# Three attention stages of an eight-core network kernel: the order of their matmuls, their banks and their output pieces

## The chip, the cores and the metric

The kernel runs on the 8 cores of one Trainium2 chip. Each core executes the same program on its own rows and writes its own part of the output; the cores exchange nothing. The metric is the device time of the slowest core in microseconds (us): 1711.39 us is the median of three runs of the kernel before (1709.65 to 1715.33).

A core has five engines that run their own instruction streams and wait for each other by semaphores: TensorE (PE) multiplies matrices and writes into PSUM, which has eight banks; VectorE (DVE) and ScalarE (ACT) read PSUM and compute by element; GpSimd (POOL) works on SBUF; SyncE (SP) starts most transfers. PEld is the loading of weights into TensorE.

## The reference

Four layers are computed one after the other; each is `x = x + attention(norm(x)) * silu(ffn(norm(x)))`. The change touches the attention of two of them.

Layer L1, attention in chunks of 64 tokens, 16 heads of width 64:

```python
scores = jnp.einsum('bhgqd,bhgkd->bhgqk', qb, kb) * scale
attn = jax.nn.softmax(scores, axis=-1)
ob = jnp.einsum('bhgqk,bhgkd->bhgqd', attn, vb)
```

Layer L3 has a global attention (16 heads of width 8, rotary positions, 1024 keys), and as its other branch a network of six layers, each with a local attention (window of 32 queries that sees 64 keys, 16 heads of width 64) and a gated feed-forward:

```python
for i in range(DEPTH):
    x = attn_layer(shift_tokens(x), Wqkv[i], q_scale[i], k_scale[i], Wo[i]) + x
    x = ffn_layer(shift_tokens(x), ln_g[i], ln_b[i], W1[i], b1[i], W2[i], b2[i]) + x
```

## The kernel before

Every engine's program is written out by hand: what stands in a row on an engine is executed in that order, and an instruction that waits holds back all that stand behind it. No scheduler is involved. All matmuls are in float32; the compiler turns one such `matmul` into two passes, and one `transpose` into one.

**Chunk attention** (`chunks_and_experts`, from L1073) walks over 8 tiles of 128 tokens. Between its steps (`turn` L1089, `scores` L1080, `weigh` L1096, `back`, `project`) TensorE computes 31 blocks of expert weights, five for each tile (`expert`, with `up` and `down`), so that tile 7 has none left. `scores` and `weigh` are 32 matmuls of a 64 by 64 part of the array each. A part is given by the half of the input partitions (`half`) and the half of the output partitions (`j`). The loops run over `j`, then `pair`, then `half`: two parts alternate, sixteen pairs of matmuls long, and then the other two.

**Local attention alone** (`window_attention`, L523) is run for the first two of the six layers with 4 tiles of 128 tokens. A tile passes `scores` (TensorE), `first` (DVE: scale out of the bank), the mask (POOL), `shift` (DVE: maximum and subtraction), `exp` (ACT), `turn` (TensorE: transposes of the weights), `keep_turned` (ACT), `weigh` (TensorE), `divide` (DVE), `back` (transposes), `copy_back` (ACT), and `output` multiplies it by the output weights. Banks 0 to 3 hold scores of two tiles, 4 and 5 what is turned, 6 and 7 what is weighed and turned back. `weigh(i)` therefore waits for `copy_back(i-1)`.

**Local beside global attention** (`window_and_rope`, L1968) is run for the other four layers, with 3 local tiles and 8 units of the global attention (`Rope`, from L1748; a unit is 128 queries of one group's head, u = 0 to 7). A global unit passes `scores` (L1865; banks 4 and 5), `greatest` (DVE, L1895), `exponent` (ACT, L1914), two halves of `turn` (L1873; banks 6 and 7), `high_half` (ACT), `low_half` (DVE), `weigh` (L1882; bank 7), `finish` (DVE) and `divide` (ACT). `scores(u+1)` overwrites what `exponent(u)` reads. With each unit stands one step of a local tile: turned with unit 3i, weighed with 3i+1, turned back with 3i+2.

Each stage ends with `store`, which adds the output to the residual, and a barrier.

## Time and profile before

| | |
|---|---|
| median of three runs | 1711.39 us |
| the profiled execution | 1728.63 us |
| its span, on core 5 | 1726.8 us |
| mean granted TensorE clock of core 5 | 0.861 of full |
| TensorE matmul busy | 1449.9 us (84%) |
| VectorE busy | 1010.9 us (59%) |
| ScalarE busy | 773.9 us (45%) |
| GpSimd busy | 231.2 us (13%) |

The profile is one execution, read on the slowest of its cores. The span goes from the first to the last instruction; the execution's own time is 1.8 us more. The stages follow each other, so what a stage loses or gains goes into the time in full. Times of day in the rows are us from the start of the span. A row of the timeline may join several instructions (x64); its duration then goes from the start of the first to the modelled end of the last, so it overlaps the next by a little. In brackets stands how long the engine sat idle before it, and what ended that.

### The profile page before, as it was taken

To read this page: it belongs to the slowest core of one execution; us is meant where nothing else is said; L and a number is where in the kernel's file an instruction comes from. 1 tells how busy PE (TensorE), PEld (TensorE's weight loads), DVE (VectorE), ACT (ScalarE), POOL (GpSimd) and SP (SyncE) were. 2 spreads that over 40 slices of the span, in tenths; PEclk is the share of its full clock that TensorE was granted. 3 is DMA by queue.
4 is the path that set the end of the run, shared out by engine and by line. 5 is a ranking of instruction groups with operands and counts; after the bars stand their busy time and mean duration, and the time that the engine had idled before them with its cause. 6 is when DMAs were issued, how large, how long until landed. Compare 5 with 4: busy or idle time off the path is not lost. (4 is left out here: it accounts for less than half of the span.)

```text
span 1726.8 us, 31504 instructions; the slowest of 8 cores (1680.5 to 1726.8 us)
## 1 busy us (share of the span) xinstructions
PE 1449.9 (84%) x12506; PEld 832.5 (48%) x12506; DVE 1010.9 (59%) x1511; ACT 773.9 (45%) x1367; POOL 231.2 (13%) x217
## 2 busy tenths in 40 slices
PE   7999899579999999999758668678778788878775
PEld 3445499545555555555423343444354355355354
DVE  4824566346666556666667735735666664675674
ACT  4434355226655556555425225224344343344343
POOL 0001102300000000000002302302211310310310
PEclk9989999769999999999868587567798677699788
DMA  7002145110000000000304304202302300400500
GB/s 233 1 1 58 32 127 171 37 52 17 13 17 12 12 18 13 13 1 1 120 0 97 88 14 107 79 14 56 102 2 61 110 2 21 116 36 17 136 2 17
DMA packets 48734, 87.46 MB, mean 51 GB/s; under 512 B 10112, under 2 KB 29328, under 8 KB 47184
## 3 DMA queue, kind: packets, MB, share of 16 engines
q1 hardware_dynamic: 45536, 76.14, 16.1%
q0 software_dynamic: 2224, 8.03, 1.6%
q8 instruction: 106, 1.74, 0.4%
q10 hardware_dynamic: 832, 1.26, 0.2%
q14 instruction: 36, 0.29, 0.1%
HBM read 47.91 MB, written 5.24 MB: 31 GB/s over the span
## 5 line engine op out<-in xcount | busy, mean ns | idle before, releaser
L1642 DVE TENSOR_REDUCE l2a_top<-banks 128x1 f32<-128x1024 f32 x128 | 156.8, 1225 | 160.7 <-PE banks L1568 148.3
L1578 PEld LDWEIGHTS banks<-ident,l2a_p 128*128 128x128 f32 x1024 | 109.7, 141 | 100.0 <-ACT l2a_p L1698 69.7
L1698 ACT ACTIVATE l2a_p<-banks,l2a_top 128x1024 f32<-128x1024 f32 x128 | 142.6, 1114 | 15.5 <-DVE l2a_top L1642 5.5
L1568 PE MATMUL banks<-l2a_k,l2a_q 64*128 64x512 f32 x512 | 145.9, 648 | 2.0 <-PEq L1500 2.0
L1689 ACT COPY l2a_pt<-banks 128x512 f32<-128x512 f32 x128 | 74.9, 585 | 161.8 <-PE banks L1578 161.8
L1578 PE MATMUL banks<-ident,l2a_p 128*128 128x128 f32 x1024 | 139.9, 280 | 2.4 <-ACT l2a_p L1698 2.4
L1592 PE MATMUL banks<-l2a_pt,l2a_v 128*64 128x256 f32 x1024 | 137.4, 390 | 0.0
L2564 PE MATMUL banks<-l3f_sh,l3f_wq 128*128 128x512 f32 (+4 forms) x192 | 109.2, 666 | 26.0 <-issue 16.6
L1870 PE MATMUL banks<-l3a_k,l3a_q 128*128 128x512 f32 x128 | 80.4, 762 | 14.0 <-PEq L2495 14.0
L2516 ACT COPY l3f_straight<-banks 128x512 f32<-128x512 f32 (+4 forms) x96 | 49.1, 512 | 91.9 <-PE banks L2564 48.8
L1651 DVE COPY l2a_pt<-banks 128x512 f32<-128x512 f32 x128 | 87.1, 680 | 3.3 <-PE banks L1578 3.3
L1592 PEld LDWEIGHTS banks<-l2a_pt,l2a_v 128*64 128x64 f32 x1024 | 63.6, 136 | 51.9 <-issue 25.3
L2636 DVE TENSOR_TENSOR l3f_rot<-l3f_rot,l3f_table 128x512 f32<-128x512 f32 (+4 forms) x96 | 64.8, 681 | 33.2 <-DMA l3f_rot<-l3f_straight 33.0
L2564 PEld LDWEIGHTS banks<-l3f_sh,l3f_wq 128*128 128x128 f32 x192 | 40.5, 234 | 85.3 <-issue 72.3
L1737 POOL COPY l2a_wide<-l2a_sum 128x256 f32<-128x256 f32 x32 | 12.8, 400 | 470.0 <-DVE l2a_sum L1655 470.0
L1879 PE MATMUL banks<-ident,l3a_p 128*128 128x128 f32 x256 | 43.5, 307 | 34.7 <-ACT l3a_p L1921 24.3
L1921 ACT ACTIVATE l3a_p<-banks,l3a_top 128x1024 f32<-128x1024 f32 x32 | 35.6, 1114 | 81.5 <-DVE l3a_top L1900 81.5
L2619 POOL TENSOR_TENSOR l3f_k<-l3f_k,l3f_rot 128x416 f32<-128x416 f32 (+2 forms) x48 | 52.7, 1099 | 143.2 <-DVE l3f_rot L2636 143.2
L1568 PEld LDWEIGHTS banks<-l2a_k,l2a_q 64*128 64x128 f32 x512 | 39.2, 186 | 51.9 <-issue 38.0
L2469 PE MATMUL banks<-l3f_wv,l3f_sh 128*128 128x512 f32 x100 | 60.8, 695 | 0.0
L1900 DVE TENSOR_REDUCE l3a_top<-banks 128x1 f32<-128x1024 f32 x32 | 39.1, 1223 | 36.2 <-PE banks L1870 36.0
L1904 DVE TENSOR_TENSOR l3a_pt<-banks,l3a_pt 128x512 bf16<-128x512 f32 x64 | 41.7, 687 | 29.9 <-ACT l3a_pt L1927 29.9
(422 smaller groups left out, 2796.8 us busy)
## 6 DMA issues: line engine op xcount, KB each, us to landing
l3f_rot<-l3f_straight SPq DMA_DIRECT2D x60, 128.0 KB, 2.4
l3f_wq<-in_l3f_wqk SPq DMA_DIRECT2D x7, 1024.0 KB, 6.5
moe_ew<-in_moe_experts SPq DMA_DIRECT2D x16, 386.0 KB, 5.3
l3f_v<-l3f_v SPq DMA_DIRECT2D x32, 192.0 KB, 3.5
l3f_rot<-l3f_straight SPq DMA_DIRECT2D x48, 104.0 KB, 2.2
l2a_q<-l2a_q SPq DMA_DIRECT2D x32, 128.0 KB, 2.3
l3f_rot<-l3f_straight SPq DMA_DIRECT2D x42, 96.0 KB, 2.2
l3f_wv<-in_l3f_wv SPq DMA_DIRECT2D x7, 512.0 KB, 6.8
```

Source lines behind the costliest of these rows:

```text
L1568: ins = pe.matmul(k.bank[:, 2 * (u % 2) + c, :], b.q[r, h ^ c, P * qi:P * qi + P], b.k[r, h, :], start=True, stop=True)
L1578: ins = pe.transpose(k.bank[:, 4 + half, P * c:P * c + P], p[:, u % 2, at:at + P], k.ident[:, :])
L1592: ins = pe.matmul(k.bank[DH * h:DH * h + DH, 6, 0:GW], b.v[:, c, DH * h:DH * h + DH], pt[:, m % 2, h, c, :], start=c == 0, stop=c == KT - 1)
L1642: dve.tensor_reduce(top[:, u % 4:u % 4 + 1], two(2 * (u % 2)), AX.X, ALU.max, negate=True).then_inc(S["top"], 1)
L1651: dve.tensor_copy(pt[:, m % 2, h, 4:8, at:at + P], k.bank[:, 5, :].rearrange("p (a b) -> p a b", b=P)).then_inc(S["kept_b"], 1)
L1689: act.copy(pt[:, m % 2, h, 0:4, at:at + P], k.bank[:, 4, :].rearrange("p (a b) -> p a b", b=P)).then_inc(S["kept_a"], 1)
L1698: act.activation(p[:, u % 2, :], two(2 * (u % 2)), ACT.Exp, bias=top[:, u % 4:u % 4 + 1], accum_out=total[:, m % 2, i:i + 1]).then_inc(S[" ...
L1870: ins = pe.matmul(self.k.bank[:, 4 + c, :], self.q[:, h, P * qi:P * qi + P], self.key[:, tok(c)], start=True, stop=True)
L2469: return pe.matmul(psum, sh[:, first + WIN * i:first + WIN * i + P], wv[:, e % 2, :], start=True, stop=True)
L2564: pe.matmul(k.bank[:, i % 4, 0:wide(i)], wq[:, tile(i), :], sh[:, CT - wide(i):CT], start=True, stop=True).then_inc(S["qk"], 1)
L2619: pool.tensor_tensor(dest(i), dest(i), rot[:, i % 4, 0:wide(i)], ALU.add).then_inc(S["sum"], 1)
L2636: dve.tensor_tensor(rot[:, i % 4, 0:wide(i)], rot[:, i % 4, 0:wide(i)], table[:, (3 if i < PAIRS else 1), 0:wide(i)], ALU.mult).then_inc(S ...
```

## The change

Chunk attention: the loops of `scores` and `weigh` run over `pair`, then `j`, then `half`, so that all four 64 by 64 parts of the array take turns.

Local attention alone: the last two tiles are weighed and turned back in the banks of their own scores (0 and 1, 2 and 3) and no longer wait for the copy of the tile before; tile 2 is weighed right behind tile 1, ahead of the turning of tile 3 and the turning back of tile 1. The last tile's shares go to the buffer of its exponentials. The output comes in three pieces (tile 0; tiles 1 and 2; tile 3) in place of two, into banks 6 and 7, and is stored in two.

Local beside global: TensorE computes the scores of unit u+1 before it turns unit u; VectorE finds the maxima of unit u+1 before the low halves of unit u. The first local tile's scores, and their scaling, stand ahead of the first global unit's. ScalarE computes the exponentials of local tile i+1 with the unit that turns tile i back, no longer with the next. The output comes in three pieces, the first with unit 6, into banks 0 and 1.

```diff
@@ window_attention, tensor
             def weigh(i):
                 pe.wait_ge(S["pt"], i + 1)
-                if i:
+                if 0 < i < TI - 2:
                     pe.wait_ge(S["o"], i)
...
-            for i in range(TI):
-                if i + 1 < TI:
-                    turn(i + 1)
+            for i in range(TI - 2):
+                turn(i + 1)
                 weigh(i)
                 if i + 3 < TI:
                     scores(i + 3)
-                if i + 1 == TI:
-                    pe.wait_ge(S["read"], TI)
-                    output(0, m.width - P)
-                back(i)
-            pe.wait_ge(S["o"], TI)
+                    back(i)
+            weigh(TI - 2)
+            turn(TI - 1)
+            back(TI - 3)
+            weigh(TI - 1)
+            back(TI - 2)
+            pe.wait_ge(S["o"], TI - 2)
+            output(0, P)
+            back(TI - 1)
+            output(P, m.width - P)
             output(m.width - P, m.width)
@@ chunks_and_experts, scores and weigh
-                        for j in range(JW):
-                            for pair in range(PAIRS):
+                        for pair in range(PAIRS):
+                            for j in range(JW):
                                 for half in range(2):
@@ window_and_rope, tensor
-            rope.scores(pe, 0)
             scores(0)
+            rope.scores(pe, 0)
             for u in range(U):
+                if u + 1 < U:
+                    rope.scores(pe, u + 1)
                 rope.turn(pe, u, 0)
                 rope.turn(pe, u, 1)
-                if u + 1 < U:
-                    rope.scores(pe, u + 1)
...
                 rope.weigh(pe, u)
-            pe.wait_ge(A["o"], TI - 1)
-            output(0, m.width - RW)
+                if u == U - 2:
+                    pe.wait_ge(A["read"], TI)
+                    output(0, RW)
+            output(RW, m.width - RW)
             back(TI - 1)
-            pe.wait_ge(A["o"], TI)
             output(m.width - RW, m.width)
@@ window_and_rope, vector
-            rope.greatest(dve, 0)
             first(0)
+            rope.greatest(dve, 0)
             shift(0)
             for u in range(U):
+                if u + 1 < U:
+                    rope.greatest(dve, u + 1)
                 rope.low_half(dve, u, 0)
                 rope.low_half(dve, u, 1)
-                if u + 1 < U:
-                    rope.greatest(dve, u + 1)
@@ window_and_rope, scalar
-                if at == 0:
-                    exp(i)
+                if u == 0:
+                    exp(0)
                 if u + 1 < U:
                     rope.exponent(act, u + 1)
...
                 if at == 2:
                     copy_back(i)
+                    exp(i + 1)
```

TensorE in the middle of the local layers beside global attention, units 3 and 4 (l3a is the global attention, l3f the local one; `l3a_k,l3a_q` are scores, `ident,l3a_p` turns, `l3a_vp,l3a_pt` the weighing). Before:

```order
L1879 MATMUL banks<-ident,l3a_p 128x128 x8
L1870 MATMUL banks<-l3a_k,l3a_q 128x512 x2
L2010 MATMUL banks<-ident,l3f_p 128x128 x8
L2000 MATMUL banks<-l3f_k,l3f_q 32x64 x64
L1887 MATMUL banks<-l3a_vp,l3a_pt 128x24 x8
L1889 MATMUL banks<-l3a_vp,l3a_pt 128x16 x8
```

After, the same unit:

```order
L1887 MATMUL banks<-l3a_k,l3a_q 128x512 x2
L1896 MATMUL banks<-ident,l3a_p 128x128 x8
L2027 MATMUL banks<-ident,l3f_p 128x128 x8
L2017 MATMUL banks<-l3f_k,l3f_q 32x64 x64
L1904 MATMUL banks<-l3a_vp,l3a_pt 128x24 x8
L1906 MATMUL banks<-l3a_vp,l3a_pt 128x16 x8
```

The next unit's scores moved from behind the eight transposes to in front of them; nothing else of the unit moved.

TensorE at the end of the local attention alone, from the third turning to the barrier (`l3f_v,l3f_pt` weighs, `ident,l3f_ov` turns back, `l3f_o,l3f_wo` is the output). Before:

```order
L550 MATMUL banks<-ident,l3f_p 128x128 x8
L562 MATMUL banks<-l3f_v,l3f_pt 32x64 x64
L569 MATMUL banks<-ident,l3f_ov 128x128 x8
L550 MATMUL banks<-ident,l3f_p 128x128 x8
L562 MATMUL banks<-l3f_v,l3f_pt 32x64 x64
L569 MATMUL banks<-ident,l3f_ov 128x128 x8
L562 MATMUL banks<-l3f_v,l3f_pt 32x64 x64
L575 MATMUL banks<-l3f_o,l3f_wo 128x384 x8
L569 MATMUL banks<-ident,l3f_ov 128x128 x8
L575 MATMUL banks<-l3f_o,l3f_wo 128x128 x8
```

After:

```order
L561 MATMUL banks<-ident,l3f_p 128x128 x8
L573 MATMUL banks<-l3f_v,l3f_pt 32x64 x128
L561 MATMUL banks<-ident,l3f_p 128x128 x8
L580 MATMUL banks<-ident,l3f_ov 128x128 x8
L573 MATMUL banks<-l3f_v,l3f_pt 32x64 x64
L580 MATMUL banks<-ident,l3f_ov 128x128 x8
L587 MATMUL banks<-l3f_o,l3f_wo 128x128 x8
L580 MATMUL banks<-ident,l3f_p 128x128 x8
L587 MATMUL banks<-l3f_o,l3f_wo 128x256 x8
L587 MATMUL banks<-l3f_o,l3f_wo 128x128 x8
```

Tiles 1 and 2 are weighed in one run; the turning back of tile 1 moved behind the turning of tile 3; the output of 384 columns became 128 ahead of the last turning back and 256 behind it.

## Rows read from the trace of the kernel before

**Rows 1.** Stretches: length; busy PE, PEld, DVE, ACT, POOL; PEclk, DMA share, GB/s.

```profile
209.00:315.00 106.00, 100.70 (x1499) 95.03 (x1499) 67.17 (x118) 57.29 (x121) 14.20 (x15) 0.98 0.44 127
315.00:360.00 45.00, 20.66 (x194) 17.67 (x192) 14.68 (x28) 6.12 (x7) 15.11 (x16) 0.60 0.10 28
```

**Rows 2.** Timeline of TensorE, one chunk tile: start, duration, operation.

```profile
234.17 1.04 PE L1093 MATMUL banks<-ident,l1a_p 128*128 128x128 f32 x8
235.14 1.91 PE L1086 MATMUL banks<-l1a_k,l1a_q 64*64 64x64 f32 x64
236.98 1.16 PE L1066 MATMUL banks<-moe_xg,moe_ew 128*128 128x128 f32 x8
...
238.51 1.91 PE L1103 MATMUL banks<-l1a_v,l1a_pt 64*64 64x64 f32 x64
...
249.44 0.27 PE L1093 MATMUL banks<-ident,l1a_p 128*128 128x128 f32 x1
```

**Rows 3.** TensorE line L1086 (min/median/max ns), then stretches of TensorE: matmuls in flight.

```profile
L1086 PE MATMUL banks<-l1a_k,l1a_q x512: 218/218/366, 209.4 to 314.3; 64*64 64x64 f32 x171
...
235.60:235.72 0.12, 0.12 (x11) 1.00 0.62 188
236.00:236.12 0.12, 0.12 (x16) 1.00 0.84 313
...
1011.50:1011.62 0.12, 0.12 (x30) 1.00 0.00 0
```

**Rows 4.** Timeline, all engines, last chunk tile.

```profile
331.52 1.01 ACT L1187 COPY l1a_pt<-banks 128x1024 f32<-128x1024 f32 x1 [13.35 <-remote]
```

**Rows 5.** Timeline, all engines, end of the first local layer.

```profile
1000.84 1.06 ACT L654 ACTIVATE l3f_p<-l3f_p 128x1024 f32<-128x1024 f32 x1 [3.35 <-DVE l3f_p L618]
...
1002.00 1.97 PE L569 MATMUL banks<-ident,l3f_ov 128*128 128x128 f32 x8 [3.80 <-DVE l3f_ov L631]
...
1003.76 1.91 PE L550 MATMUL banks<-ident,l3f_p 128*128 128x128 f32 x8
...
1011.12 1.47 PE L562 MATMUL banks<-l3f_v,l3f_pt 64*32 64x64 f32 x128 [1.19 <-ACT l3f_o L664]
...
1012.52 5.43 PE L575 MATMUL banks<-l3f_o,l3f_wo 128*128 128x384 f32 x16
...
1019.92 2.05 PE L575 MATMUL banks<-l3f_o,l3f_wo 128*128 128x128 f32 x16 [1.10 <-ACT l3f_o L664]
1022.01 0.69 DVE L2676 TENSOR_TENSOR x_normed<-banks,x_normed 128x512 f32<-128x512 f32 x1 [8.16 <-PE banks L575]
```

**Rows 6.** Busy time by stretch: the first global layer's attention.

```profile
1232.10:1297.80 65.70, 51.22 (x1072) 35.96 (x1072) 40.35 (x59) 29.71 (x50) 7.05 (x3) 0.92 0.09 31
```

**Rows 7.** Timeline of ScalarE, first global layer: exponentials of units 2 and 5.

```profile
1252.58 1.11 ACT L1921 ACTIVATE l3a_p<-banks,l3a_top 128x1024 f32<-128x1024 f32 x1 [2.39 <-DVE l3a_top L1900]
...
1270.71 1.11 ACT L1921 ACTIVATE l3a_p<-banks,l3a_top 128x1024 f32<-128x1024 f32 x1 [2.35 <-DVE l3a_top L1900]
```

**Rows 8.** Timeline of VectorE there, unit 3.

```profile
1262.23 1.29 DVE L1904 TENSOR_TENSOR l3a_pt<-banks,l3a_pt 128x512 bf16<-128x512 f32 x2 [0.99 <-ACT l3a_pt L1927]
1263.78 1.23 DVE L1900 TENSOR_REDUCE l3a_top<-banks 128x1 f32<-128x1024 f32 x1 [0.26 <-PE banks L1870]
```

**Rows 9.** Timeline of TensorE there, units 3 and 6, and the output.

```profile
1261.40 0.63 PE L1879 MATMUL banks<-ident,l3a_p 128*128 128x128 f32 x4 [0.74 <-DVE l3a_raw L1912]
1261.86 1.88 PE L1870 MATMUL banks<-l3a_k,l3a_q 128*128 128x512 f32 x4
1263.70 1.09 PE L2010 MATMUL banks<-ident,l3f_p 128*128 128x128 f32 x8
1264.72 1.48 PE L2000 MATMUL banks<-l3f_k,l3f_q 64*32 64x64 f32 x128
...
1280.05 3.51 PE L1870 MATMUL banks<-l3a_k,l3a_q 128*128 128x512 f32 x4
...
1289.43 3.70 PE L2033 MATMUL banks<-l3f_o,l3f_wo 128*128 128x256 f32 x16
```

More of the change, by code:

```diff
@@ L529, in window_attention, with weighed, shares @@
     JW = P // W
+    OUT = 6
+    assert TI > 3
+    def weighed(i):
+        return 6 if i < TI - 2 else 2 * (i % 2)
+    def shares(i):
+        return m.ov[:, :, :, :] if i + 1 < TI else m.p[:, i % 2, :, :, :]
     with nc.Block() as block:
@@ L561, in weigh @@
                             r = slice(64 * p, 64 * p + 64)
-                            ins = pe.matmul(k.bank[W * j:W * j + W, 6 + p, DH * pair:DH * pair + DH],
+                            ins = pe.matmul(k.bank[W * j:W * j + W, weighed(i) + p, DH * pair:DH * pair + DH],
                                             m.pt[r, i % 2, pair, W * j:W * j + W], m.v[r, JW * i + j, DH * pair:DH * pair + DH], start=True, stop=True)
@@ L568, in back @@
                 for pair in range(PAIRS):
-                    ins = pe.transpose(k.bank[:, 6 + pair // 4, P * (pair % 4):P * (pair % 4) + P],
-                                       m.ov[:, pair, :, :].rearrange("p a b -> p (a b)"), k.ident[:, :])
+                    ins = pe.transpose(k.bank[:, weighed(i) + pair // 4, P * (pair % 4):P * (pair % 4) + P],
+                                       shares(i)[:, pair, :, :].rearrange("p a b -> p (a b)"), k.ident[:, :])
                 ins.then_inc(S["back"], 1)
             def output(of, to):
+                pe.wait_ge(S["o"], to // P)
                 for pair in range(PAIRS):
-                    ins = pe.matmul(k.bank[:, 0, of:to], wo[:, pair, :], m.o[:, pair, of:to], start=pair == 0, stop=pair == PAIRS - 1)
+                    ins = pe.matmul(k.bank[:, OUT + (to == m.width), of:to], wo[:, pair, :], m.o[:, pair, of:to], start=pair == 0, stop=pair == PAIRS - 1)
                 ins.then_inc(S["out"], 1)
@@ L628, in divide @@
                 dve.wait_ge(S["pv"], i + 1)
-                if i:
+                if 0 < i < TI - 1:
                     dve.wait_ge(S["back"], i)
-                dve.tensor_tensor(m.ov[:, :, :, :], by_pair(k.bank[:, 6:8, :]), wide(m.sum[:, i % 2, :]), ALU.mult).then_inc(S["ov"], 1)
+                dve.tensor_tensor(shares(i), by_pair(k.bank[:, weighed(i):weighed(i) + 2, :]), wide(m.sum[:, i % 2, :]), ALU.mult).then_inc(S["ov"], 1)
             first(0)
@@ L645, in _ @@
                 divide(i)
-            dve.wait_ge(S["out"], 2)
-            store(dve, k.bank[:, 0, 0:m.width]).then_inc(S["stored"], 1)
+            for n, (of, to) in enumerate(((0, m.width - P), (m.width - P, m.width))):
+                dve.wait_ge(S["out"], n + 2)
+                store(dve, k.bank[:, OUT + n, of:to], of, to).then_inc(S["stored"], 1)
         @block.scalar
@@ L663, in copy_back @@
                 act.wait_ge(S["back"], i + 1)
-                act.copy(m.o[:, :, P * i:P * i + P], k.bank[:, 6:8, :].rearrange("p a (b c) -> p (a b) c", c=P)).then_inc(S["o"], 1)
+                act.copy(m.o[:, :, P * i:P * i + P], k.bank[:, weighed(i):weighed(i) + 2, :].rearrange("p a (b c) -> p (a b) c", c=P)).then_inc(S["o"], 1)
             exp(0)
@@ L1098, in weigh @@
                         pe.wait_ge(C["pt"], i + 1)
-                        for j in range(JW):
-                            for pair in range(PAIRS):
+                        for pair in range(PAIRS):
+                            for j in range(JW):
                                 for half in range(2):
@@ L2031, in output @@
             def output(of, to):
+                pe.wait_ge(A["o"], to // RW)
                 for pair in range(PAIRS):
-                    ins = pe.matmul(k.bank[:, 4, of:to], wo[:, pair, :], m.o[:, pair, of:to], start=pair == 0, stop=pair == PAIRS - 1)
+                    ins = pe.matmul(k.bank[:, int(to == m.width), of:to], wo[:, pair, :], m.o[:, pair, of:to], start=pair == 0, stop=pair == PAIRS - 1)
                 ins.then_inc(A["out"], 1)
+            scores(0)
             rope.scores(pe, 0)
-            scores(0)
             for u in range(U):
+                if u + 1 < U:
+                    rope.scores(pe, u + 1)
                 rope.turn(pe, u, 0)
                 rope.turn(pe, u, 1)
-                if u + 1 < U:
-                    rope.scores(pe, u + 1)
                 i, at = step(u)
@@ L2105, in _ @@
                 rope.finish(dve, u)
-            dve.wait_ge(A["out"], 2)
-            store(dve, k.bank[:, 4, 0:m.width]).then_inc(A["stored"], 1)
+            for n, (of, to) in enumerate(((0, m.width - RW), (m.width - RW, m.width))):
+                dve.wait_ge(A["out"], n + 2)
+                store(dve, k.bank[:, n, of:to], of, to).then_inc(A["stored"], 1)
         @block.scalar
@@ L2673, in _, with store @@
                         dve.tensor_tensor(dest(NR - 1), dest(NR - 1), rot[:, (NR - 1) % 4, 0:width], ALU.add).then_inc(S["sum"], 1)
-                def store(dve, psum):
-                    return dve.tensor_tensor(x[:, first:], psum, x[:, first:], ALU.add)
+                def store(dve, psum, of, to):
+                    return dve.tensor_tensor(x[:, first + of:first + to], psum, x[:, first + of:first + to], ALU.add)
                 def add(i):
```

2 lines of the change are left out of this document (1 added, 1 removed).

## The prediction

> **What bounds the kernel now.** I took the clocks of the cores first, then busy time by stretch, then the timelines. The profiled core spans 1726.8 us at a mean granted clock of 0.861; its execution took 1728.6 us, 17 us above the median of 1711.4. The sum below is made against 1728.6 and carried over to the median unchanged. The three places that the change touches have three limits.
>
> In the chunk attention TensorE is busy 100.70 of 106 us, VectorE 67.17, ScalarE 57.29 [rows 1]: what TensorE saves counts almost in full. A tile goes from one turning to the next in 249.44 - 234.17 = 15.27 us [rows 2]. Behind 315 us TensorE is idle for more than half of the stretch.
>
> In the local layers a tile runs through a chain of engines; TensorE waits 3.80 us for the division, 1.19 for the copy back, 1.10 for the next copy [rows 5].
>
> In the global layers all engines have idle time: in 65.7 us TensorE is busy 51.22, VectorE 40.35, ScalarE 29.71 [rows 6]. There a unit is a loop: exponential, transposes, next scores, maximum, next exponential. The second transposes wait 0.74 us more for VectorE, the maximum starts 0.26 us after its idle began, when the scores end, and ScalarE waits 2.4 us for the maximum [rows 7 to 9]. Three units take 1270.71 - 1252.58 = 18.13 us, 6.04 each [rows 7].
>
> **Chunk attention in fours.** The 64 passes of scores or weighing take 236.98 - 235.14 = 1.84 us to the start of the next operation, 28.8 ns each [rows 2]. Nothing before runs them in fours on purpose, but the middle of such a run does: there the loop goes over from one `j` to the other, all four parts are busy, and 16 passes are in flight in 0.12 us where 11 are otherwise [rows 3]. A pass lasts 218 ns in the trace [rows 3], so a number in flight divided by 0.338 us gives the rate: 11 gives the 30 ns seen, 16 gives 21 ns, with passes of the alternating stretches mixed in. The local layers' passes, over eight parts of 64 by 32, show 30 in flight [rows 3], and 128 of them take 1.40 us to the next operation, 10.9 ns each [rows 5]. So one pass in fours lies between 10.9 and 28.8 ns. I take half of what two parts need, 14.4 ns, nearer to the eights, since independent parts explain all three figures: 0.92 us for 64, 0.92 us saved. 14 such runs (eight of scores, six of weighing) stand ahead of the last expert block: 14 x 0.92 = 12.9. The experts' hidden products are then closer behind on VectorE: it stands behind the shift (2.4 us) and the divide (1.2), and laid by its own rows a tile waits about 0.2 us more, six times: -1.0. Sum 12, between 0 and 14 x (1.84 - 0.70) = 16.
>
> The last two weighings bring nothing in my sum. ScalarE sat idle for 13.35 us until something that the profile calls remote let it go on [rows 4], while GpSimd issued the 16 gathers of expert results; TensorE was held there too. That stretch starts with the last expert block's result and only moves forward as a whole. If it didn't hold, they would bring 2 x 0.92.
>
> The Trainium skill, TensorE: Matmul & The Clock Gate, section "Wait — 56ns, not 53.3ns?", states that start to start never drops below about 25 ns however few columns there are. By that figure the 14 runs would save 14 x 64 x 3.8 ns = 3.4 us, as an estimate from that page. The eights above, at 10.9 ns, differ from it, so the measurement decides; a milder form of it is a rival below.
>
> **Local attention alone, two layers.** Now the exponentials of tile 3 end at 1001.9, and its turning starts only at 1003.76, behind the turning back of tile 1 [rows 5]. After: tile 2 is weighed in the wait of 3.80 us before; turning of tile 3 at 1002.0, 1.9 us; turning back of tile 1, 1.9, to 1005.8. ScalarE's order is kept, so the copy back of tile 1 (1.0) stands ahead of keeping the turned tile 3 (1.0): weighing of tile 3 at 1007.8 in place of 1011.12. This is the wait that the change adds, 2 us, and it is counted. Then weighing 1.4, turning back of tile 2 1.0, output of 128 columns 1.9, turning back of tile 3 1.0, output of 256 columns 3.6 (3.70 in [rows 9], less overlap) and 2.05 for the last: 1018.8, where the store starts. Its piece of 128 columns I take at 0.3 against 0.69. Before: the store ended at 1022.7 [rows 5]. That is 3.6 us a layer, 7 in two. Half of what was hidden behind 5.43 us of output before (division, 1.2) is now behind the turning back and the small output, 2.9 us together, so no wait comes in there. If the clock stays low over the two waits of about 2 us, the work of 1.4 + 1.0 + 1.9 costs about 3 us more and leaves 0.6 a layer. Bounds 1 and 9 for two.
>
> **Local beside global, four layers.** With scores ahead, a unit's exponential is followed at once by the next scores, and the transposes lie under the maximum. What then bounds a unit is TensorE's own row [rows 9], starts to starts: scores 1.75, two halves of transposes 1.0, weighing 0.45, beside the local step. Turning with scores of the next tile: 1.0 + 1.45, and 0.3 of waiting for exponentials: 6.0. Weighing: 1.45 and 0.2 of waiting: 4.9. Turning back: here VectorE is the bound, since maximum 1.23 and low halves 1.29 [rows 8] stand behind the scores 1.75, with 0.4 of finishing the former unit in between, ahead of the weighing 0.5: 5.2. Three units 16.1 instead of 18.13: 0.68 a unit. From unit 2 to 7 that is 5 x 0.68 = 3.4. At the start local scores now go ahead of the global ones, which delays the first exponential by some 2 us but has the mask and the shift done earlier; before, the shift (2.4 us) held the first low halves and the second maximum. Laid out this nets 1.5. At the end the output of 3.70 becomes 1.9, and 1.9 goes to unit 6, where it holds up the last transposes; the store is shorter: 0.3. A layer 5.2, four 21. The moved exponentials and `copy_back` are ScalarE's, busy 29.71 of 65.7 [rows 6]; behind them wait the next high halves, 0.4 us, inside the 6.0. If the start brings nothing and each unit 0.4: 2.3 a layer, 9; at the other end 28.
>
> The granted clock comes on top. Seven of the 28 scores behind the first ones in these four layers took 2.90 to 3.62 us, of which 3.51 stands in [rows 9], where 1.88 is the rule; each stands behind idle time in its unit (0.74 of it before the second transposes). Seven times some 1.5 us is about 10 us in all. The new order has 0.2 to 1.2 us of idle time a unit; I give it 3 of the 10, from 0 to 10.
>
> Sum: 12 + 7 + 21 + 3 = 43. 1728.6 - 43 = 1685.6 for an execution like the profiled one; 1711.4 - 43 = 1668.4, rounded up to **1669 us**.
>
> **Rivals.** What this kernel's measurement can tell from no change is about 0.3%, 5 us.
>
> - *All as forecast*, 1656 to 1681. Chance 0.62.
> - *Fours don't run as fours*: passes are issued no faster than 25 to 28.8 ns. Against it speak the 16 in flight and the eights. Chunk 0 to 3: 1711.4 - 33 = 1678 to 1681. Chance 0.12.
> - *The global loop keeps its length*, because ScalarE's and VectorE's orders hold the exponential instead: only 9 of 21, and no clock back: 1711.4 - 28 = 1683. The idle times of both engines speak against it. Chance 0.12.
> - *The clock comes back in full*, with the upper ends in the global layers: 43 + 6 + 6, 1656 or below. TensorE idle times shrink, which speaks for it; the waits of 2.6 and 1.8 us at each layer's start against. Chance 0.10.
> - *Slower: TensorE at half clock in the global layers.* In the new order its row is the bound, so a unit at 1.2 GHz costs its full extra, about 4.5 us, where before part of it lay under other engines' work. The point from which this decides is 43 / 4.5, ten of the 32 units beyond those that are slow now. With 15: 1711.4 - 43 + 67 = 1736. The half clock is in the rows, but only after idle times that the change shortens. Chance 0.03.
> - *It does nothing measurable*, gains and new waits even out: 1711. Chance 0.01.
>
> **How the numbers follow.** The likeliest case gives 1669. The range reaches from 1655 to 1688, which takes in the two rivals with smaller gains but for their tails. Faster by over 0.3%: 0.62 + 0.12 + 0.12 + 0.10 = 0.96. Within 0.3%: 0.01. Slower: 0.03.
>
> **What would show it.** Chunk passes: 64 of scores in 0.9 to 1.0 us, a tile in 13.6 us, 209 to 315 us down by 12. If they still take 1.8, the fours have failed. Local layers: the weighing of tile 3 some 3.3 us earlier against the exponentials of tile 3, no TensorE wait ahead of the last output. Global layers: three units in 16.1 us between exponentials, scores directly behind the exponential, transposes under the maximum; their stretches 60 us in place of 65.7, with a granted clock at or above 0.92 in the first. The forecast would be wrong above all if the clock falls at the start of these layers, or if the maximum waits for low halves of the unit before.

## The result, and the profile of the changed kernel

The changed kernel takes 1665.7 us, median of five runs, beside 1715.2 for the kernel before in the same comparison. The ratio is 0.9704, with a 95% interval of 0.9662 to 0.9746: some 50 us faster. A second comparison gave 1663.8 us and a ratio of 0.9686 (0.9631 to 0.9742). The forecast was 1669, 43 us below 1711.4.

The profiled execution of the changed kernel took 1659.2 us (span 1657.3, core 0). In some executions of every kernel, the profiled one of the kernel before among them (0.87 on one die against 0.89), the cores of a die show a lower clock and take longer: the ratios and the medians of E1 to E12 leave these out, and the stages are compared by medians over cores and layers and not by the two spans.

The page of the changed kernel, busy time by engine, then two groups (line, engine, operation, count | busy, mean ns | idle before). The maximum (L1917) was preceded by 36.2 us of idle VectorE before, and a global score (L1887) took 762 ns in the mean:

```profile
PE 1394.2 (84%) x12602; PEld 807.0 (49%) x12602; DVE 1009.2 (61%) x1517; ACT 771.3 (47%) x1367; POOL 231.4 (14%) x217
...
L1887 PE MATMUL banks<-l3a_k,l3a_q 128*128 128x512 f32 x128 | 72.1, 691 | 10.2 <-ACT l3a_p L1938 10.2
...
L1917 DVE TENSOR_REDUCE l3a_top<-banks 128x1 f32<-128x1024 f32 x32 | 39.2, 1225 | 28.9 <-PE banks L1887 28.6
```

The group in which the change shows most is the exponential of the global units. Before, ScalarE waited for the maximum ahead of all 32 of them, 81.5 us in sum (its row on the page of the kernel before); in the changed kernel, core 0, it waits ahead of four, the first of each layer, 21.6 us:

```profile
L1921 ACT ACTIVATE l3a_p<-banks,l3a_top 128x1024 f32<-128x1024 f32 x32 | 35.6, 1114 | 81.5 <-DVE l3a_top L1900 81.5
```

Busy time by stretch of the changed kernel, core 0: chunk attention, its tail, the first global layer's attention; they answer to [rows 1, 6]. The last one is 57.4 us long where it was 65.7, at a granted clock of 0.97 where it was 0.92; ScalarE's work is the same (29.45 against 29.71):

```profile
196.50:302.00 105.50, 99.32 (x1512) 88.73 (x1510) 71.41 (x123) 61.88 (x129) 14.21 (x15) 0.97 0.45 127
302.00:345.00 43.00, 18.65 (x208) 14.19 (x199) 15.51 (x30) 6.02 (x8) 15.09 (x16) 0.71 0.12 30
1201.60:1259.00 57.40, 47.54 (x1088) 35.36 (x1088) 40.14 (x60) 29.45 (x50) 7.05 (x3) 0.97 0.10 35
```

TensorE in a chunk tile (start, duration, operation), for [rows 2]. From scores to the next operation 230.49 - 229.40 = 1.09 us, where it was 1.84; from turning to turning 242.20 - 228.43 = 13.77, where it was 15.27:

```profile
228.43 1.04 PE L1110 MATMUL banks<-ident,l1a_p 128*128 128x128 f32 x8
229.40 1.16 PE L1103 MATMUL banks<-l1a_k,l1a_q 64*64 64x64 f32 x64
230.49 1.16 PE L1083 MATMUL banks<-moe_xg,moe_ew 128*128 128x128 f32 x8
...
232.02 1.16 PE L1120 MATMUL banks<-l1a_v,l1a_pt 64*64 64x64 f32 x64
...
242.20 1.04 PE L1110 MATMUL banks<-ident,l1a_p 128*128 128x128 f32 x8
```

The end of the first local layer, for [rows 5]. The exponentials of tile 3 end at 987.51 and its weighing starts 4.5 us later (before 9.2); the stores are two:

```profile
986.45 1.06 ACT L671 ACTIVATE l3f_p<-l3f_p 128x1024 f32<-128x1024 f32 x1 [2.16 <-DVE l3f_p L634]
...
988.00 1.09 PE L561 MATMUL banks<-ident,l3f_p 128*128 128x128 f32 x8
...
991.99 1.73 PE L573 MATMUL banks<-l3f_v,l3f_pt 64*32 64x64 f32 x128 [2.02 <-ACT l3f_pt L677]
...
995.41 2.36 PE L587 MATMUL banks<-l3f_o,l3f_wo 128*128 128x128 f32 x16
...
998.48 5.40 PE L587 MATMUL banks<-l3f_o,l3f_wo 128*128 128x256 f32 x32
...
1003.92 0.29 DVE L2697 TENSOR_TENSOR x_normed<-banks,x_normed 128x128 f32<-128x128 f32 x1 [1.23 <-PE banks L587]
```

The first global layer: the exponentials of units 2 and 5, for [rows 7], three units in 16.53 us (before 18.13); no idle time stands in brackets ahead of them, so ScalarE no longer waits there for the maximum:

```profile
1219.34 1.13 ACT L1938 ACTIVATE l3a_p<-banks,l3a_top 128x1024 f32<-128x1024 f32 x1
...
1235.87 1.13 ACT L1938 ACTIVATE l3a_p<-banks,l3a_top 128x1024 f32<-128x1024 f32 x1
```

TensorE there, a unit and the last output, for [rows 9]: scores, transposes and local work stand close, and what is left is a wait for low halves (`l3a_pt`), up to 0.77 us, and in the middle of the weighing of unit 2 a gap of 0.69 us that ends with "issue", so that nothing that the profile shows was waited for:

```profile
1221.62 0.19 PE L1906 MATMUL banks<-l3a_vp,l3a_pt 128*128 128x16 bf16 x2 [0.69 <-issue]
...
1226.15 0.36 PE L1904 MATMUL banks<-l3a_vp,l3a_pt 128*128 128x24 bf16 x8 [0.77 <-DVE l3a_pt L1921]
...
1226.56 1.96 PE L1887 MATMUL banks<-l3a_k,l3a_q 128*128 128x512 f32 x4
1228.36 1.04 PE L1896 MATMUL banks<-ident,l3a_p 128*128 128x128 f32 x8
1229.62 1.09 PE L2027 MATMUL banks<-ident,l3f_p 128*128 128x128 f32 x8 [0.22 <-ACT l3f_p L2137]
...
1256.61 2.05 PE L2051 MATMUL banks<-l3f_o,l3f_wo 128*128 128x128 f32 x16 [1.10 <-ACT l3f_o L2145]
```

By stage, in us, from the first score to the end of the last store. Local: median over 2 layers and 8 cores; global: over 4 layers and 8 cores, and its three pieces. These are worked out from the timelines of all cores. The kernels are those of the next section; "E11" was profiled at a lower clock (0.86 to 0.89), so its column "from there to 7" is not to be compared.

| kernel | local | global | to exponential 2 | from there to 7 | to the end |
|---|---|---|---|---|---|
| before | 50.9 | 67.0 | 21.6 | 32.3 | 12.9 |
| E4: scores and maximum ahead | 49.9 | 61.0 | 20.5 | 27.9 | 13.1 |
| E8: with the exponential moved | 50.0 | 60.0 | 21.0 | 26.1 | 13.7 |
| E3: the whole global part | 50.8 | 59.4 | 20.7 | 26.1 | 12.7 |
| changed | 46.0 | 59.7 | 20.5 | 26.9 | 12.7 |
| E12: changed, global scores first | 46.8 | 60.1 | 21.1 | 26.2 | 12.7 |
| E11: changed, global output in one | 47.4 | 61.7 | 20.7 | 27.6 | 13.7 |

The kernels that keep a part as it was agree with the first row: global 67.1 and 67.2, and 32.3 for the loop (from exponential 2 to 7), in E1 and E2. The local part takes 49.9 in E1 and E4, a little less than in the first row, so 49.9 is its base.

In the chunk attention the time from the first scores to the last down product of the experts fell from 102.4 to 106.2 us (the cores of E2 to E4, with this part as before) to 95.0 to 98.6, some 8 us.

### The profile page after: what moved, and what is told of

It reads as the page before. It is cut to its first block and busy times, and to the rows that moved or that the text cites. A ratio compares the mean times of both kernels' runs of the same rounds, so it can differ in the third digit from the quotient of the medians.

```text
span 1657.3 us, 31702 instructions; the slowest of 8 cores (1635.7 to 1657.3 us)
## 1 busy us (share of the span) xinstructions
PE 1394.2 (84%) x12602; PEld 807.0 (49%) x12602; DVE 1009.2 (61%) x1517; ACT 771.3 (47%) x1367; POOL 231.4 (14%) x217
## 5 line engine op out<-in xcount | busy, mean ns | idle before, releaser
L2585 PE MATMUL banks<-l3f_sh,l3f_wq 128*128 128x512 f32 (+4 forms) x192 | 103.5, 634 | 26.5 <-issue 16.8
L1887 PE MATMUL banks<-l3a_k,l3a_q 128*128 128x512 f32 x128 | 72.1, 691 | 10.2 <-ACT l3a_p L1938 10.2
L2490 PE MATMUL banks<-l3f_wv,l3f_sh 128*128 128x512 f32 x100 | 57.3, 658 | 0.0
L2580 PE MATMUL banks<-x_stream,l3f_sel 32*128 32x416 f32 (+2 forms) x96 | 43.8, 747 | 15.9 <-DVE l3f_k L2662 15.8
L1917 DVE TENSOR_REDUCE l3a_top<-banks 128x1 f32<-128x1024 f32 x32 | 39.2, 1225 | 28.9 <-PE banks L1887 28.6
L2676 DVE COPY l3f_v<-banks 64x512 f32<-64x512 f32 x50 | 34.7, 694 | 32.6 <-PE banks L2490 31.7
L2640 POOL TENSOR_TENSOR l3f_q<-l3f_q,l3f_rot 128x384 f32<-128x384 f32 (+2 forms) x42 | 45.5, 1083 | 62.0 <-DVE l3f_rot L2657 62.0
```

Of the source, the lines that this page charges most:

```text
L1887: ins = pe.matmul(self.k.bank[:, 4 + c, :], self.q[:, h, P * qi:P * qi + P], self.key[:, tok(c)], start=True, stop=True)
L2490: return pe.matmul(psum, sh[:, first + WIN * i:first + WIN * i + P], wv[:, e % 2, :], start=True, stop=True)
L2585: pe.matmul(k.bank[:, i % 4, 0:wide(i)], wq[:, tile(i), :], sh[:, CT - wide(i):CT], start=True, stop=True).then_inc(S["qk"], 1)
L2640: pool.tensor_tensor(dest(i), dest(i), rot[:, i % 4, 0:wide(i)], ALU.add).then_inc(S["sum"], 1)
```

## The experiments

**E1, E2, E3: each part alone.** E1 has only this edit; E2 and E3 have the two attention functions of the change, one each.

```diff
-                        for j in range(JW):
-                            for pair in range(PAIRS):
+                        for pair in range(PAIRS):
+                            for j in range(JW):
```

> The kernel before with the two loops of the chunk attention exchanged and nothing else. My theory after the result: 64 passes take 1.09 us instead of 1.84, so from the first scores to the last down product 14 x 0.75 = 10 us go, and nothing behind it comes back: 9 us faster, 8 to 11. The forecast's own term was 12. The rival that passes are issued every 25 ns: 3.4 us. A second rival, that the stall of about 16 us during the gathers of expert results (on one die in each of the two executions seen) was brought from one die to the other by this edit: then the die with the stall is die 0 here, and die 1 without the edit.

Measured: ratio 0.9965 (0.9945 to 0.9984), so 3 to 9 us faster, 6.4 by the medians (1703.9 against 1710.3), below the theory's 8 to 11. A row of it, core 2 (268.79 to 269.88, 1.09 us for 64 passes):

```profile
268.79 1.16 PE L1086 MATMUL banks<-l1a_k,l1a_q 64*64 64x64 f32 x64
269.88 1.16 PE L1066 MATMUL banks<-moe_xg,moe_ew 128*128 128x128 f32 x8
```

The whole chunk stage (from the first scores to the end of the first addition to the residual behind it) takes 143.3 us on die 1 where E2 to E4 take 151.1, 8 us less, and the stall stayed on die 1: the edit didn't move it. The 1.09 us for 64 passes, 17.0 ns each, are there with this edit alone, and the 25 ns rival falls. The interval leaves out the forecast's 12.

> The kernel before with the new order, banks and output pieces of the local attention alone (two layers), the rest as before. Theory: 4.5 us a layer, 9 us faster, 7 to 10. The forecast's term: 3.6 a layer, 7. Rival, that the gain of these layers in the changed kernel came from a higher clock that the other parts left behind: 1 to 4 us here.

Measured: ratio 0.9961 (0.9943 to 0.9980), 6.3 us by the medians, 3 to 10; the stages are 45.3 us instead of 49.9 (E4's, with that part as before), 4.6 a layer, as the theory had it. The 6.3 us are below its 7 to 10 and near the forecast's 7, and the interval takes in both. By the stages the rival, that the gain needs the other parts, falls.

> The kernel before with the whole change of the combined local and global attention (four layers), the rest as before. Theory: 30 us faster, 27 to 32, each of the four stages 57 to 60 us instead of 65 to 68, and none of the global scores behind the first at 3.5 us. The forecast's terms: 21 plus 3 of clock, 24. Rival, that part of the 30 comes from the local layers ahead (another clock): under 24 here.

Measured: ratio 0.9822 (0.9795 to 0.9849), 31.6 us by the medians, 26 to 35; a stage takes 59.4. The global part alone carries two thirds of the whole. The expectation on the slow scores was wrong: over all cores 38 of 224 global scores behind the first ones still took over 2.5 us (before 47), 12 of them over 3.3. The three parts sum to 44.3 us, the whole measured 48 and 49 by the medians of its two comparisons.

**E4 and E8: what carries the global loop.** E4 moves scores and maximum alone:

```diff
             for u in range(U):
+                if u + 1 < U:
+                    rope.scores(pe, u + 1)
                 rope.turn(pe, u, 0)
                 rope.turn(pe, u, 1)
-                if u + 1 < U:
-                    rope.scores(pe, u + 1)
...
+                if u + 1 < U:
+                    rope.greatest(dve, u + 1)
                 rope.low_half(dve, u, 0)
                 rope.low_half(dve, u, 1)
-                if u + 1 < U:
-                    rope.greatest(dve, u + 1)
```

> The kernel before with one thing moved in the combined attention: the next global scores and their maximum stand ahead of the transposes and low halves. ScalarE's order, the start and the end are as before. Theory: this carries the loop's gain, three units in 16.5 to 17 us instead of 18.1, and the whole clock gain: 3 to 5 us a layer, 12 to 20 in four. Rival, that the moved exponential on ScalarE carries it, since the local exponential stands between the high halves and the next unit's exponential: then 0 to 8 in four.

Measured: ratio 0.9870 (0.9847 to 0.9893), 22.6 us by the medians, 18 to 26 by the interval: the middle lies above the theory's 12 to 20. The rival falls. Three units of the first layer on core 0 take 1234.43 - 1217.28 = 17.15 us:

```profile
1217.28 1.13 ACT L1921 ACTIVATE l3a_p<-banks,l3a_top 128x1024 f32<-128x1024 f32 x1
...
1234.43 1.13 ACT L1921 ACTIVATE l3a_p<-banks,l3a_top 128x1024 f32<-128x1024 f32 x1
```

By the table it brings 6.0 of the 7.3 us a stage, 4.4 of them in the loop. It also brings the clock: slow scores fall from 47 to 20 of 224, and what they cost over 2.0 us each falls from 8.4 to 2.0 us a core. Part of the 4.4 is this clock: before, the scores of unit 7 were slow in 31 of 32 stages. In the one stage of the profile of the kernel before, and one of E1's, where all scores of units 3 to 7 ran at full clock, the loop took 30.6 us and not 32.3.

E8 adds this on ScalarE:

```diff
-                if at == 0:
-                    exp(i)
+                if u == 0:
+                    exp(0)
...
                 if at == 2:
                     copy_back(i)
+                    exp(i + 1)
```

> As the kernel with scores and maximum ahead (60.7 to 62.3 us a stage), and ScalarE's local exponential moved from behind the high halves of the first step to behind the copy back of the step before. Local scores still stand behind the first global ones, and the output is one piece. Theory: 0.3 to 1 us less a stage, 1 to 4 us in four layers. Rival, that the exponential now makes the high halves or the division late: 0 to 1 us more a stage.

Measured: a stage takes 60.0 in place of 61.0, and the loop alone 26.1 in place of 27.9, with some of it lost at start and end. The theory holds for the stage and the rival falls. The time, 1688.2 beside 1711.7 (ratio 0.9836, 0.9771 to 0.9901), can't tell it from E4.

**E12 and E11: start and output of the global part.** E12 undoes the local scores ahead, E11 the output pieces there.

```diff
-            scores(0)
             rope.scores(pe, 0)
+            scores(0)
```

> The changed kernel, in which the combined attention starts as before, with the first global scores ahead of the local ones and the maximum ahead of the mask. The forecast put the start at 1.5 us a layer, the traces of the two kernels put the exponential of unit 2 at 2.7 us less behind the start of the stage. Theory, that most of those 2.7 come from scores ahead, not from the start: 0 to 1 us more a stage than the changed kernel. Rival, that local first brings them: 1.5 to 2.7 us more a stage, 6 to 11 us in four layers.

Measured: 60.1 a stage where the changed kernel has 59.7 and 60.1 in its two profiles; ratio 0.9714 (0.9656 to 0.9771). The start is 0.6 us longer, though the first exponential comes 1.8 us earlier (5.0 instead of 6.8 us): the theory holds, local first brings about half a microsecond. E12 also shows what local first does to the clock. The second global scores (unit 1) then stand behind a wait of 2.55 us for the first exponential, and they are slow in 22 to 32 of the 32 stages of each kernel that starts so (the changed one, E3, E10, E11 and others); they are slow in none of E4, E8 and E12, where the first local scores fill most of that wait (0.7 to 0.9 us of it are left). Here are these scores of the changed kernel on core 0, in the first layer at a granted clock of 1.00, and in the fourth layer of its second profile at 0.58:

```profile
1208.55 1.98 PE L1887 MATMUL banks<-l3a_k,l3a_q 128*128 128x512 f32 x4 [2.55 <-ACT l3a_p L1938]
```

```profile
1574.91 3.36 PE L1887 MATMUL banks<-l3a_k,l3a_q 128*128 128x512 f32 x4 [2.55 <-ACT l3a_p L1938]
```

Where they ran at full clock (10 and 7 of 32 stages in the two profiles of the changed kernel) the exponential of unit 2 came 17.7 us behind the start and the stage took 57.4 and 57.6; in the others it came at 20.5 or later, and the stage took 60.1 in most.

E12's loop is 0.7 us shorter than the changed kernel's, which hides what its start loses. The gap in the weighing of unit 2 ("issue", 0.2 to 1.6 us) stands in at least 23 of the 24 stages of the changed kernel's first three layers, in 7 of E12's, and in none of E3, E8 and E10. Three units take 16.5 us with it and 15.7 without.

> The changed kernel, in which the combined attention puts its output out as before: 3.5 us in one piece behind the last unit, then the last one, and one store. With ahead and exponential but neither local first nor pieces a stage took 59.7 to 61.1, in the changed kernel 57.1 to 60.8 (median 60.1). Forecast's terms: pieces 0.3, start 1.5 a layer. Theory: 0.5 to 1.5 us more a stage than the changed kernel, 2 to 6 us in four layers. Rival, that the piece beside unit 6 delays the last units as much as it shortens the end: 0 or below.

Measured: only two executions count, 1676.9 and 1685.3 us beside 1727.4, too few for a ratio, and the profile's stages were taken at a lower clock, so the end alone decides. It is 13.7 us instead of 12.7 (as in E8 against E3): the pieces bring 1.0 a layer, inside the theory's 0.5 to 1.5, where the forecast had 0.3. The piece costs 3.70 us behind unit 7, and unit 7's second transposes wait for VectorE in the place where the changed kernel puts the first output:

```profile
1250.69 0.63 PE L1896 MATMUL banks<-ident,l3a_p 128*128 128x128 f32 x4 [0.75 <-DVE l3a_raw L1929]
...
1253.28 3.70 PE L2050 MATMUL banks<-l3f_o,l3f_wo 128*128 128x256 f32 x16
```

**E10: local attention, the new order without its pieces.**

```diff
-            pe.wait_ge(S["o"], TI - 2)
-            output(0, P)
+            output(0, m.width - P)
             back(TI - 1)
-            output(P, m.width - P)
             output(m.width - P, m.width)
```

> The changed kernel, in which the local attention alone keeps the new order and banks, but puts its output out as before: the first 256 columns in one piece ahead of the last turning back, one store. By the forecast's own layout the pieces bring the shorter store (0.4 us) and the cover of 1.9 us over the last division: about 1 us a layer of the 4.6, so these two stages take 46.5 instead of 45.4, the rest of the gain is the order's. Rival, that the pieces carry it, because the early output waits for the copy back of tile 2: 48 to 49 us.

Measured: 50.0 us a stage, above the rival's 48 to 49 too, beside 46.8 to 47.5 for the kernels with pieces in the same comparison (E9, E11, E12): the pieces carry 3 us a layer, and my theory falls in favour of the rival. The time, a ratio of 0.9810 (0.9750 to 0.9870) where E12's is 0.9714, is some 17 us longer, more than two layers explain; it rests on two executions, and its profile had cores at 0.85, so it is not used. From the weighing of tile 3 to the end of the store this takes 986.12 - 971.00 = 15.1 us, the changed kernel 1004.21 - 991.99 = 12.2:

```profile
971.00 1.93 PE L573 MATMUL banks<-l3f_v,l3f_pt 64*32 64x64 f32 x128 [2.02 <-ACT l3f_pt L674]
...
975.93 5.43 PE L587 MATMUL banks<-l3f_o,l3f_wo 128*128 128x384 f32 x16 [1.10 <-ACT l3f_o L678]
...
983.34 2.05 PE L587 MATMUL banks<-l3f_o,l3f_wo 128*128 128x128 f32 x16 [1.10 <-ACT l3f_o L678]
...
985.43 0.69 DVE L2694 TENSOR_TENSOR x_normed<-banks,x_normed 128x512 f32<-128x512 f32 x1 [11.22 <-PE banks L587]
```

The reader is to see the two 1.10 in brackets. The new order puts the turning back of tile 2 directly ahead of the output, and that output then waits for its copy; the piece of tile 0 needs neither and lies over that wait. The order alone starts the last weighing 5 us earlier behind the exponentials (4.4 us in place of 9.2, medians) and gives nearly as much or as much back behind it (15.1 on this core, 16.2 in the median, in place of 11.6): without the pieces it brings nothing. What the pieces would bring in the old order was not run.

**E5, E6, E7, E9: the stall behind the last chunk tile.** In the profiles of all kernels above one die lost about 16 us there, the other nothing. The changed kernel once more:

> The changed kernel itself once more, beside kernels that differ from it in one thing. The three parts alone brought 6.4, 6.3 and 31.6 us in the medians of fast runs (1710.3 less 1703.9, 1704.0 and 1678.7). If they add up, this kernel takes 1666, 1663 to 1669. Which die holds the stall of 16 us during the gathers: if it goes with the chip, die 1 as in the four kernels on this chip; if it goes with the program, die 0 as in the first execution of this kernel.

Measured: 1663.8 us; the sum of the parts holds. The stall is on die 0 here and in all kernels of this comparison, E8 too, while it was on die 1 in the comparison of E1 to E4, before included. E10 to E12, a third comparison, have it on die 0 again. In the forecast's own comparison the profile of the kernel before has it on die 1 and that of the changed one on die 0; whether these two come from one chip is not on record. So it goes with the chip (or its state), not with the program. Its rows, changed kernel, core 0 (first profile): the first gather, the last weighing, and what follows:

```profile
306.53 0.94 POOL L1022 DMA_INDIRECT moe_xg<-moe_sorted_y,moe_slot  x1 [20.50 <-DMA moe_sorted_y<-moe_yb]
...
313.18 0.80 PE L1120 MATMUL banks<-l1a_v,l1a_pt 64*64 64x64 f32 x36 [1.63 <-issue]
314.23 0.21 PE L1120 MATMUL banks<-l1a_v,l1a_pt 64*64 64x64 f32 x1 [0.26 <-issue]
...
329.11 0.50 PE L1120 MATMUL banks<-l1a_v,l1a_pt 64*64 64x64 f32 x6 [0.45 <-issue]
331.00 1.97 PE L1128 MATMUL banks<-ident,l1a_ov 128*128 128x128 f32 x8 [1.39 <-DVE l1a_ov L1273]
```

The 64 passes come in dribs, and each gap ends with "issue": the profile shows no semaphore that they wait for. On core 4 of the same execution they take 1.20 us. E6 holds the gathers:

```diff
                     pool.wait_ge(E["y1"], 16 * (BATCHES // 2))
+                    pool.wait_ge(C["pv"], MT)
```

> The changed kernel, with the 16 gathers of expert results held on GpSimd until the last tile of the chunk attention has been weighed; nothing else is changed. Theory, that the gathers of the cores starve TensorE's instruction supply on one die: the last weighing takes 1 us on all cores, nobody stalls, the y transposes start about 11 + 22 = 33 us after the last down product, where now they start 22 us behind it on the undisturbed die and 37 to 38 us on the other: the slowest core 5 us faster, 3 to 7, the faster die 10 us slower, and the difference of the dies gone. Rival, that the stall has another cause (the expert results' stores, or other traffic that goes on anyway): the last weighing still takes 15 us on one die, and the kernel is 15 to 27 us slower there.

Measured: the last weighing takes 1.2 us on all eight cores; core 0:

```profile
306.60 1.16 PE L1121 MATMUL banks<-l1a_v,l1a_pt 64*64 64x64 f32 x64 [1.10 <-ACT l1a_pt L1205]
...
308.58 0.94 POOL L1023 DMA_INDIRECT moe_xg<-moe_sorted_y,moe_slot  x1 [30.24 <-PE banks L1121]
```

The chunk stage takes 136.9 and 134.5 us on the two dies instead of 142.2 and 126.2, near the theory's 5 less and 10 more; the y transposes start 25 to 27 us behind the last down product, where it had 33. The time, 1660.4 us and a ratio of 0.9667 (0.9602 to 0.9731), is 3 us below the changed kernel's 1663.8 and can't be told from it. That the gathers make the stall is shown; that it is the fetching of TensorE's instructions that they hold up is only the reading that fits "issue".

E7 spreads the experts (`EACH = 4` for `EACH = 5`), so that only turning back and projecting are left behind the last one.

> The changed kernel with four expert blocks beside each tile of the chunk attention in place of five, so that the last expert block stands in the last tile and only turning back and projecting are left behind it. Theory of the starved instructions: hardly any TensorE work lies in the gathers any more, so the stall costs nothing: from the first scores to the last down product 8 to 13 us more than now, the y transposes 22 us behind it on both dies, the slowest core 2 to 7 us faster. Rival, that the stall moves with the gathers whatever is left on TensorE (it would then hit the transposes and the layer norm behind): 8 to 13 us slower.

Measured: the stall is gone on all cores, and the rival falls; to the last down product 104.7 to 107.7 us, and the stage takes 137.9 and 136.0. The y transposes start 17 us behind that product and not 22. Ratio 0.9701 (0.9635 to 0.9768), 1662.8 us: same as the changed kernel, so the 2 to 7 us are not shown.

E9 lets four gathers go and holds twelve:

```diff
                             for n in range(CHOICES):
+                                if (i, n) == (2, 0):
+                                    pool.wait_ge(C["pv"], MT)
```

> The changed kernel with four of the 16 gathers of expert results let go as now and the other twelve held on GpSimd until the last tile of the chunk attention has been weighed. With all 16 held the last weighing took 1.16 us on every core and the gathers ended 11.5 to 13.1 + 18.7 us behind the last down product. Theory, that the starving needs many gathers at once behind the weighing: four of them (3.4 to 8.4 us behind the down product) leave the weighing at 1.2 us, and the gathers end 4 to 5 us earlier than when held: 1657, 4 to 5 us faster than held, 7 to 8 than the changed kernel. Rival, that a few gathers are enough to starve the weighing: it takes 5 to 15 us on die 0 (or 1), and nothing is gained over the changed kernel.

Measured, core 0: the weighing still takes 1.16 us (at most 1.31 on any core), with four gathers out ahead of it, and the last gather stands 26.4 us behind the last down product instead of 31.8:

```profile
307.62 0.94 POOL L1024 DMA_INDIRECT moe_xg<-moe_sorted_y,moe_slot  x1 [20.49 <-DMA moe_sorted_y<-moe_yb]
...
315.38 1.16 PE L1122 MATMUL banks<-l1a_v,l1a_pt 64*64 64x64 f32 x64 [1.10 <-ACT l1a_pt L1206]
...
316.84 0.94 POOL L1024 DMA_INDIRECT moe_xg<-moe_sorted_y,moe_slot  x1 [4.54 <-PE banks L1122]
```

The chunk stage takes 131.4 and 131.1 us on cores 0 and 1, 5 us less than with all held and 11 less than the stalled die of the changed kernel; the other six ran their experts at a lower clock (104 to 106 us to the last down product in place of 96). As for the time, all kernels of that comparison were some 16 us slower (before 1727.4), and the ratio is 0.9708 (0.9670 to 0.9747); E12 beside it, the changed kernel with the other start and all gathers let go, took 1677.2 us, E9 1678.7. So the mechanism is shown and a faster kernel is not: no version here is shown to beat the changed one.

## Why the prediction held, and which of its steps did not

The direction, the time (1669 against 1666) and the three mechanisms held. That the sum came out so close is in part luck, since its terms were off both ways. Term by term:

- *Fours, forecast 12, measured 6.4 (3 to 9) in time and about 8 in the stage.* The mechanism was right and the size wrong: 64 passes take 1.09 us to the next operation, not 0.92. I halved the whole 1.84 us. Within a run at full clock the starts lie 26.8 ns apart before and 15.0 after, which is nearly half; but from the last start to the next operation it is 0.15 us in both kernels, and that part did not halve. 14 runs at 1.84 - 1.09 = 0.75 us are 10.5, less the 1.0 of VectorE that was taken off. The Trainium skill, TensorE: Matmul & The Clock Gate, section "Wait — 56ns, not 53.3ns?", states that start to start never drops below about 25 ns; the rows at 1.09 us for 64 passes differ from it, where successive passes go to different parts of the array: so the measurement decides.
- *The last two weighings, 0.* Right on the stage: it fell by the same 8 us on the stalled die and on the other. But the reason was half seen. What was read as ScalarE's wait for something remote [rows 4] is part of a stall that only one die has, and it holds TensorE too. On the profiled core the transposes ended at 325.3, ScalarE's copy of them started 6.2 us later at 331.52, and then the passes of the weighing came in dribs, 11.6 us for 64. On the other die the gathers themselves are the bound. The rows of the kernel before:

```profile
324.27 1.04 PE L1093 MATMUL banks<-ident,l1a_p 128*128 128x128 f32 x8
...
332.58 1.97 PE L1103 MATMUL banks<-l1a_v,l1a_pt 64*64 64x64 f32 x32 [7.28 <-ACT l1a_pt L1187]
```

- *Local alone, forecast 3.6 a layer, measured 4.6.* The layout put the turning of tile 3 and the turning back of tile 1 at half clock, 1.9 us each. They took 1.09 and 1.04, with tile 2's weighing now close ahead of them. From the exponentials to the last weighing it is 4.5 us and not 5.9; behind it 12.2 and not 11.3. The pieces, which the forecast treated as an aside, decide: without them the order brings nothing (E10).
- *Global, forecast 5.2 a layer and 3 of clock in all, together 24, measured 31.6 (26 to 35).* Start: 1.5 forecast, 1.1 in the table, which is 3.9 where the scores of unit 1 run at full clock (21.6 to 17.7) and 1.1 or less where they don't. Loop: the five units from 2 to 7 were laid out at 5 x 6.04 - 3.4 = 26.8 and take 26.9, but they had taken 32.3 before and not 30.2. At full clock they had taken 30.6, so the order brings 3.7 (3.4 forecast) and the other 1.7 a layer are slow scores that are gone, which belong to the next term. Three units take 16.5 where 16.1 was forecast, and 15.7 without the gap in unit 2, which the forecast did not have. Tail: 0.3 forecast, 0.2 measured in sum, in which the pieces are worth 1.0.
- *Clock, forecast 3 of 10.* This step of the prediction failed in size and in place. Among units 3 to 7 the slow scores cost 8.3 us a core before and nothing in the changed kernel: by the 1.7 a stage about 7 us came back there. Among units 1 and 2 they cost 0.2 before and 3.3 to 4.2 after, so that by the scores alone 4 to 5 of 8.4 came back. That the clock falls at the start of these layers is what the forecast named as its worst case; it does so in 22 and 25 of 32 stages, for almost 3 us each, and the loop's gain covers it. In the fourth global layer of the second profile of the changed kernel, core 2 needed 57.2 us and core 0 60.6: 1.9 of it up to the exponential of unit 2, nothing in the loop, 1.5 behind it. Here is the same output piece on core 2, and then on core 0, both with work up to it:

```profile
1612.16 2.00 PE L2051 MATMUL banks<-l3f_o,l3f_wo 128*128 128x96 f32 x16
```

```profile
1584.14 2.69 PE L1887 MATMUL banks<-l3a_k,l3a_q 128*128 128x512 f32 x4
...
1615.33 2.80 PE L2051 MATMUL banks<-l3f_o,l3f_wo 128*128 128x96 f32 x16
```

- The forecast's errors offset each other: 4 to 6 too much in the chunks, 2 and 7 too little behind.

The changed kernel has more slow scores than E4 (27 and 31 of 224 against 20). That goes with the start and not with the pieces: E12, with pieces and global scores first, has 21, and E8 has 21.

Open: why the scores of units 0 and 1 are slow in all or nearly all stages of E3 and E10 and only in 22 and 25 of the changed kernel's, what makes the gap in unit 2 that some of the kernels don't have, and what ties the stall to one die.

## What to carry to other kernels

In a loop that several engines share, look for the instruction that starts the longest chain (here the next scores) and issue it first, ahead of work that has slack; that one move alone (with its maximum) gave 22.6 us, over two thirds of its part's gain and nearly half of the whole, the clock's share included. Then look at what stands behind the wait at the start: there the clock fell, and it took almost 3 us of a stage. An early piece of output is worth its place when it lies over a wait that a new order creates: judge order and pieces together. Before an estimate by scaling ("four parts, so half of two parts") becomes a term, take off what does not scale: here 0.15 us of every 1.84.

## What the hardware showed beyond that

- At full clock, 64 by 64 passes that take turns over all four parts of the array start every 15.0 ns, against 26.8 over two parts and 10.0 for 64 by 32 passes over eight. Counted to the next operation, 0.15 us behind the last start, they are 17.0, 28.8 and 10.9 ns each.
- Sixteen indirect gathers, issued every 1.25 us, held up TensorE's 64 passes: the last weighing ended 23 to 30 us behind the last down product on all four cores of one die, and 10 to 13 us behind it on those of the other. Which die it is held through a whole comparison and differed between comparisons. Four gathers ahead of the weighing did no harm. That it is the supply of instructions is argued, not shown.
